# Products with three square matrices over a lane: 512 columns at once in place of two halves of 256

**Trace summary.** One profiled execution on the slowest core, in us unless ns is written; L12 is line 12 of the kernel. 1 busy time (PEld: TensorE's weight loads), 2 busy tenths in 40 slices (PEclk: granted clock), 3 DMA queues, 4 the chain that ended last, 5 costly groups with the idle time before them and its releaser, 6 DMA issues.

```text
span 139.5 us, 3018 instructions; the slowest of 8 cores (138.5 to 139.5 us)
## 1 busy us (share of the span) xinstructions
PE 132.5 (95%) x1072; PEld 129.8 (93%) x1072; DVE 102.5 (73%) x332; ACT 90.8 (65%) x234; POOL 53.7 (38%) x73
## 2 busy tenths in 40 slices
PE   6989999999999999999999999999999999999950
PEld 6879999999999999999999899999999999999930
DVE  0478888699997869587999987384987985612673
ACT  3767799977686789999967833534697475324220
POOL 1000009969542279999324406320110261420241
PEclk9999999999999999999999999999999999999995
DMA  4999500000000510000000000000000000000112
GB/s 127 199 289 276 223 1 5 0 5 0 0 0 5 50 25 0 7 0 0 2 0 5 2 0 0 5 0 0 0 2 5 0 0 5 0 0 0 42 38 75
DMA packets 2991, 4.86 MB, mean 35 GB/s; under 512 B 544, under 2 KB 1312, under 8 KB 2976
## 3 DMA queue, kind: packets, MB, share of 16 engines
q1 hardware_dynamic: 2976, 4.66, 12.4%
HBM read 4.13 MB, written 0.53 MB: 33 GB/s over the span
## 4 chain that ended last, share of the span: by engine, by line
PE 82%; DVE 7%; DMA 4%; ACT 2%; issue 1%; SPq 1%; POOLq 1%; POOL 0%; DVEq 0%
PE bank L666 10%; PE bank L667 10%; PE bank L673 10%; PE bank L650 6%; PE bank L645 6%; PE bank L646 6%; PE bank L640 6%; PE bank L815 5%; DMA At_f<-adjT 4%; PE bank L727 4%; PE bank L762 3%; PE bank L761 3%; PE bank L767 2%; PE bank L803 1%; PE bank L656 1%; PE bank L659 1%
## 5 line engine op out<-in xcount | busy, mean ns | idle before, releaser
L1187 POOL TENSOR_TENSOR rstd<-rstd,neg_half 128x2 f32<-128x2 f32 x16 | 11.2, 699 | 40.0 <-DVE rstd L1092 40.0
L1183 POOL TENSOR_TENSOR t_lo<-hT,t_hi 128x256 fp32r<-128x256 f32 x16 | 11.8, 738 | 31.3 <-ACT t_hi L865 31.3
L666 PE MATMUL bank<-adjT_hi,n_hi 128*128 128x256 f32 x64 | 16.7, 286 | 0.0
L667 PE MATMUL bank<-adjT_lo,n_hi 128*128 128x256 f32 x64 | 16.5, 282 | 0.0
L865 ACT ACTIVATE n_hi<-bank 128x256 fp32r<-128x256 f32 x24 | 9.4, 390 | 8.7 <-PE bank L762 7.8
L673 PE MATMUL bank<-adjT_hi,n_lo 128*128 128x256 f32 x64 | 12.2, 287 | 0.0
L1021 DVE TENSOR_TENSOR n_lo<-bank,n_hi 128x256 fp32r<-128x256 f32 x24 | 10.1, 420 | 2.9 <-ACT n_hi L865 2.6
L666 PEld LDWEIGHTS bank<-adjT_hi,n_hi 128*128 128x128 f32 x64 | 12.1, 189 | 0.1
L667 PEld LDWEIGHTS bank<-adjT_lo,n_hi 128*128 128x128 f32 x64 | 12.2, 190 | 0.0
L645 PE MATMUL bank<-m_hi,w_hi 128*128 128x256 f32 x40 | 11.6, 293 | 0.0
L1021 DVE TENSOR_TENSOR q_lo<-bank,q_hi 128x256 fp32r<-128x256 f32 x24 | 10.1, 419 | 2.0 <-ACT q_hi L865 1.3
(11 more groups left out here) (155 smaller groups left out, 481.0 us busy)
## 6 DMA issues: line engine op xcount, KB each, us to landing
At_f<-adjT SPq DMA_DIRECT2D x4, 256.0 KB, 6.3
A_f<-adj SPq DMA_DIRECT2D x1, 1024.0 KB, 10.9
late_raw<-late_w SPq DMA_DIRECT2D x1, 576.0 KB, 11.5
x_in<-x SPq DMA_DIRECT2D x2, 256.0 KB, 4.8
out<-x_nat SPq DMA_DIRECT2D x4, 128.0 KB, 1.7
w_raw<-w_w SPq DMA_DIRECT2D x1, 384.0 KB, 7.7
dinv_row<-dinv_scratch SPq DMA_DIRECT2D x1, 256.0 KB, 4.9
u_raw<-u_w SPq DMA_DIRECT2D x1, 128.0 KB, 6.6
```

The costliest lines, as they stand in the source:

```text
L666: pe.matmul(b1, n_hi[k][:, c, :], mat_hi[:, c, own], start=start and c == 0, stop=False)
L667: pe.matmul(b1, n_hi[k][:, c, :], mat_lo[:, c, own], start=False, stop=False)
L1183: pool.tensor_tensor(t_lo[k][:, own], hT[u][:], t_hi[k][:, own].bitcast(F32), ALU.subtract)\
L1187: pool.tensor_tensor(rstd[u][:, 1, :], rstd[u][:, 0, :], neg_half[:, 0:HC], ALU.pow)\
```

**Starting point.**

- time, median of 3 (lowest to highest): 141.42 us (141.12 to 141.84)
- profiled execution, its own time: 141.21 us
- span of its slowest core (all cores): 139.5 us (138.5 to 139.5)
- mean granted TensorE clock: 0.990 to 1.000 of full speed
- TensorE matmul busy: 132.5 us, 95%, 1072 records
- VectorE busy: 102.5 us, 73%, 332 records
- ScalarE busy: 90.8 us, 65%, 234 records
- GpSimd busy: 53.7 us, 38%, 73 records
- chain that ended last: TensorE 82%, VectorE 7%, DMA 4%, ScalarE 2%

**Reference program.**

```python
def gated(h):                       # layer 0, five times
    m = adj @ h
    z = sigmoid(m @ w3a.T + m @ w3b.T + h @ u3.T + biases)
    r = sigmoid(m @ w4a.T + m @ w4b.T + h @ u3.T + biases)
    v = tanh(m @ w5a.T + m @ w5b.T + (r * h) @ u5.T + biases)
    return (1 - z) * h + z * v
x = layernorm(x + five_times(gated, x))
x = layernorm(x + relu(chebyshev(x, adj)))     # x1 = adj.T x, x2 = 2 adj.T x1 - x
x = layernorm(x + attention(x, mask=adj))
x = layernorm(x + chebyshev(x, laplacian(adj)))
```

**Patch.** In `A0`, `A`, `XA` and `Z` one matmul now makes all 512 columns of a lane, into the whole bank `bank1` of the lane's first half. The two evictions that follow stay 256 wide, one for each half, and read their part of that bank; both wait for one signal, `mixed`. The products that overwrite the bank (`R w5`, and `Z x` for the second product of a layer) wait for both halves' evictions. `t_f` becomes one buffer per lane, so that `Z x` can also be 512 wide. The timetable's durations are 217 ns for a wide matmul (120 for a narrow one) and 155 for a transpose pair (165 before), and the urgencies of `PLAN` are new.

```diff
-STAGES += [("XA", 1), ("Y", 1), ("Z", 1), ("ZT", 1)]
+STAGES += [("XAW", 1), ("Y", 1), ("ZW", 1), ("ZT", 1)]
 STAGES += [("G", 2), ("S", 0), ("SL", 1), ("VT", 2)]
-STAGES += [("XA", 3), ("Y", 3), ("Z", 3), ("ZT3", 3)]
+STAGES += [("XAW", 3), ("Y", 3), ("ZW", 3), ("ZT3", 3)]
...
-PASS, TURN = 120, 165
+PASS, WIDE, TURN = 120, 217, 155
...
 MIXED_SPLIT = [
-    ("A m_hi", "act", COPY, "m_hi", "bank1"),
-    ("A m_lo", "dve", ELEM, "m_lo", "m_hi"),
+    ("A m_hi", "act", COPY, "m_hi", "mixed"),
+    ("A m_lo", "dve", ELEM, "m_lo", "m_hi@0 m_hi@1"),
 ]
...
+WIDE_KINDS = ("A0", "A", "XAW", "ZW")
...
+def of_lane(i):
+
+    (_, engine, *_), j = LIST[i]
+    return engine == "pe" and STAGES[j][0] in WIDE_KINDS
...
-        for u in range(UNITS):
+        for u in range(0, UNITS, HALVES if of_lane(i) else 1):
...
-        t_f, m_f = per_unit("t_f", [P, HN]), per_unit("m_f", [P, HN])
+        t_f, m_f = per_lane("t_f", [P, N]), per_unit("m_f", [P, HN])
...
+                wide = kind in WIDE_KINDS
+                mixed, nodes_out = (bank1[u][:], slice(0, N)) if wide else (b1, own)
+                both = (k * HALVES, k * HALVES + 1)
...
                 def mix_hi(h, mat_hi, mat_lo, start):
 
                     wait("n_hi", k * HALVES + h)
                     for c in range(h * HC, (h + 1) * HC):
-                        pe.matmul(b1, n_hi[k][:, c, :], mat_hi[:, c, own], start=start and c == 0, stop=False)
-                        pe.matmul(b1, n_hi[k][:, c, :], mat_lo[:, c, own], start=False, stop=False)
+                        pe.matmul(mixed, n_hi[k][:, c, :], mat_hi[:, c, nodes_out], start=start and c == 0, stop=False)
+                        pe.matmul(mixed, n_hi[k][:, c, :], mat_lo[:, c, nodes_out], start=False, stop=False)
...
                     for c in range(h * HC, (h + 1) * HC):
-                        mm = pe.matmul(b1, n_lo[k][:, c, :], mat_hi[:, c, own], start=False, stop=c == C - 1)
+                        mm = pe.matmul(mixed, n_lo[k][:, c, :], mat_hi[:, c, nodes_out], start=False, stop=c == C - 1)
                     if h == HALVES - 1:
-                        mm.then_inc(sig["bank1"][u], 1)
+                        mm.then_inc(sig["mixed" if wide else "bank1"][u], 1)
...
                 if op == "R w5":
...
-                    wait("m_lo")
+                    for unit in both:
+                        wait("m_lo", unit)
...
+                mixed = bank1[k * HALVES][:, own] if wide else b1
...
                 if op == "A m_hi":
-                    wait("bank1")
-                    copy("m_hi", m_hi[u][:], b1)
+                    wait_mixed()
+                    copy("m_hi", m_hi[u][:], mixed)
...
                 if op == "A m_lo":
-                    wait("m_hi")
-                    low("m_lo", m_lo[u][:], b1, m_hi[u][:])
+                    for unit in (k * HALVES, k * HALVES + 1):
+                        dve.wait_ge(sig["m_hi"][unit], at.now("m_hi"))
+                    low("m_lo", m_lo[u][:], bank1[k * HALVES][:, own], m_hi[u][:])
```

More of the change, by code:

```diff
@@ L82 @@
            ("X0 t_lo", "dve", ELEM, "t_lo", "t_hi hT_copied")],
[L83 to L94, removed]
+    "A0": [("A in0", "pe", 2 * WIDE, None, "n_hi@0 n_lo@0"),
+           ("A rest0", "pe", WIDE, None, "=A_in0"),
+           ("A in1", "pe", 2 * WIDE, None, "=A_in0"),
+           ("A rest1", "pe", WIDE, None, "=A_rest0 =A_in1"),
+           ("A in2", "pe", 2 * WIDE, None, "=A_in1 n_hi@1 n_lo@1"),
+           ("A rest2", "pe", WIDE, None, "=A_rest1 =A_in2"),
+           ("A in3", "pe", 2 * WIDE, None, "=A_in2"),
+           ("A last", "pe", WIDE, "mixed", "=A_rest2 =A_in3")] + MIXED_SPLIT,
+    "A": [("A hi0", "pe", 4 * WIDE, None, "n_hi@0 v_tanh"),
+          ("A lo0", "pe", 2 * WIDE, None, "=A_hi0 n_lo@0"),
+          ("A hi1", "pe", 4 * WIDE, None, "=A_hi0 n_hi@1"),
+          ("A last", "pe", 2 * WIDE, "mixed", "=A_lo0 =A_hi1 n_lo@1")] + MIXED_SPLIT,
     "R": [("R u3 hi", "pe", 2 * PASS, None, "n_lo t_hi hT_copied"),
@@ L98 @@
           ("R w4 lo", "pe", PASS, "bank0", "=R_u3_lo =R_w4_hi m_lo"),
-          ("R w5", "pe", W, None, "m_hi m_lo"),
+          ("R w5", "pe", W, None, "m_hi m_lo@0 m_lo@1"),
           ("R r_tanh", "act", BIASED, "r_tanh", "bank0"),
@@ L111 @@
           ("U h_new", "dve", ELEM, "h_new", "v_taken h_kept")],
-    "T": [("T turn", "pe", TURN, "bank0", "=A_last@p h_new"),
+    "T": [("T turn", "pe", TURN, "bank0", "=A_last h_new"),
           ("T n_hi", "act", COPY, "n_hi", "bank0"),
@@ L116 @@
           ("T t_lo", "pool", POOLED, "t_lo", "t_hi")],
-    "TL": [("T turn", "pe", TURN, "bank0", "=A_last@p h_new")] + NORM + NODES_SPLIT + X_TURNED,
+    "TL": [("T turn", "pe", TURN, "bank0", "=A_last h_new")] + NORM + NODES_SPLIT + X_TURNED,
     "XA": [("XA hi0", "pe", 4 * PASS, None, "=X_turn n_hi@0"),
@@ L122 @@
            ("XA m", "act", COPY, "m_copied", "bank1")],
+    "XAW": [("XA hi0", "pe", 4 * WIDE, None, "=X_turn@0 =X_turn@1 n_hi@0"),
+           ("XA lo0", "pe", 2 * WIDE, None, "=XA_hi0 n_lo@0"),
+           ("XA hi1", "pe", 4 * WIDE, None, "=XA_hi0 n_hi@1"),
+           ("XA lo1", "pe", 2 * WIDE, "mixed", "=XA_lo0 =XA_hi1 n_lo@1"),
+           ("XA m", "act", COPY, "m_copied", "mixed")],
     "Y": [("Y", "pe", 4 * FULL, "bank0", "=XA_lo1@p t_copied m_copied"),
@@ L125 @@
           ("Y n_lo", "dve", ELEM, "n_lo", "n_hi")],
-    "Z": [("Z x", "pe", 400, None, "t_copied m_copied"),
+    "Z": [("Z x", "pe", 400, None, "t_copied m_copied@0 m_copied@1"),
           ("Z hi0", "pe", 4 * PASS, None, "=Z_x n_hi@0"),
@@ L131 @@
           ("Z hT", "act", BIASED, "hT_copied", "bank1")],
+    "ZW": [("Z x", "pe", 864, None, "t_copied@0 t_copied@1 m_copied@0 m_copied@1"),
+          ("Z hi0", "pe", 4 * WIDE, None, "=Z_x n_hi@0"),
+          ("Z lo0", "pe", 2 * WIDE, None, "=Z_hi0 n_lo@0"),
+          ("Z hi1", "pe", 4 * WIDE, None, "=Z_hi0 n_hi@1"),
+          ("Z lo1", "pe", 2 * WIDE, "mixed", "=Z_lo0 =Z_hi1 n_lo@1"),
+          ("Z hT", "act", BIASED, "hT_copied", "mixed")],
     "ZT": [("Z turn", "pe", TURN, "bank0", "=Z_lo1@p hT_copied")] + NORM + X_SPLIT,
@@ L196 @@
 QK_UNIT = UNITS - 1
-FIRST_XA = {layer: j for layer in (1, 3) for j, stage in enumerate(STAGES) if stage == ("XA", layer)}
+FIRST_XA = {layer: j for j, (kind, layer) in enumerate(STAGES) if kind in ("XA", "XAW")}
 for layer, lo in [(1, "adj lo"), (3, "lap lo")]:
@@ L222 @@
 PLAN = {
[82 rows of a table removed]
-    23: (80373, 81669, 89385, 90681), 31: (116891, 117291, 125573, 126869), }, "norm moments": {
-    20: (71789, 75378, 81824, 81674), 24: (90708, 87990, 96522, 99113), 28: (107169, 108806, 113649, 118428),
-    32: (129625, 126281, 132942, 132083), }, "norm n_hi": { 20: (74160, 77553, 84936, 84089),
-    28: (109648, 111613, 116035, 120300), }, "norm n_lo": { 20: (74637, 78030, 85458, 84758),
-    28: (110363, 112090, 116512, 120777), }, "norm normed": { 20: (73349, 76818, 84296, 83449),
@@ L310 @@
-    24: (91940, 89222, 97754, 100631), 28: (108956, 110973, 115280, 119660), 32: (130857, 127817, 134507, 133315), },
-    "norm rstd": { 20: (72499, 76088, 82869, 82199), 24: (91210, 88492, 97024, 99901),
-    28: (108184, 109693, 114151, 118930), 32: (130127, 126783, 133777, 132585), }, "norm stats": {
-    20: (71277, 74866, 81289, 80904), 24: (90196, 87478, 96010, 98601), 28: (106657, 108086, 113137, 117916),
-    32: (129113, 125769, 132430, 131571), }, "norm summed": { 20: (70815, 74196, 80569, 80164),
@@ L315 @@
-    24: (89734, 87016, 95548, 97313), 28: (105417, 107319, 112370, 117149), }, "norm var_eps": {
-    20: (72274, 75863, 82101, 81974), 24: (90985, 88267, 96799, 99676), 28: (107959, 109468, 113926, 118705),
-    32: (129902, 126558, 133219, 132360), },
[77 rows of a table added]
+    31: (117227, 0, 124505, 0), }, "norm moments": { 20: (71926, 72866, 80054, 80204),
+    24: (89597, 92024, 96332, 96482), 28: (105165, 109297, 113754, 117345), 32: (126232, 128003, 131125, 131275), },
+    "norm n_hi": { 20: (74870, 75893, 82469, 82981), 28: (107516, 111973, 115626, 119217), }, "norm n_lo": {
@@ new lines @@
+    20: (75347, 76370, 82946, 83646), 28: (107993, 112450, 116103, 119694), }, "norm normed": {
+    20: (74230, 74742, 81829, 82341), 24: (91000, 93256, 97766, 98958), 28: (106636, 111002, 114986, 118577),
+    32: (127491, 129235, 132900, 133412), }, "norm rstd": { 20: (72686, 73576, 80579, 81249),
+    24: (90099, 92526, 96857, 98228), 28: (105667, 110272, 114256, 117847), 32: (126734, 128505, 131650, 132320), },
+    "norm stats": { 20: (70536, 72076, 79284, 79669), 24: (89085, 91512, 95562, 95947),
@@ L318 @@
+    28: (104653, 108785, 113242, 116625), 32: (125720, 126771, 130355, 130740), }, "norm summed": {
+    20: (69866, 71591, 78614, 78949), 24: (88415, 90330, 94892, 94557), 28: (103886, 107545, 112002, 115858), },
+    "norm var_eps": { 20: (72461, 73351, 80354, 80481), 24: (89874, 92301, 96632, 97696),
+    28: (105442, 110047, 114031, 117622), 32: (126509, 128280, 131425, 131552), },
 }
 SHARED_PLAN = {
```

(59 more changed lines are left out.)

**Estimate beforehand.** TensorE was taken to bound the kernel almost throughout. From 141.4 us, 5.1 came off for wide products, 1.2 was added for new gaps and 0.9 for the end: 138.4 us, range 136.8 to 141.0.

**After the run.** Slower: a run takes 1.5% more time than it did.

The changed kernel takes 143.69 us (median; 142.83 to 143.75), where the kernel before takes 141.42: a ratio of 1.0146, 95% interval 1.0111 to 1.0181. It is slower by about 2 us, where 3 us less had been forecast.

A forecast was written before the change was run, and what follows sets the result against it.

The forecast's parts named there:

- the price of a wide product: Products with the three matrices: 512 columns take about 0.216 us against 0.24 for two narrow ones, about 5.1 us saved.
- what lockstep adds along the way: Both halves of a lane ready together, sharing ScalarE and VectorE: 1.2 us of new gaps over nine rounds and the start.
- the lane's chain: Product to product: some 14 steps, about 8.5 us, plus 2.6 us of product, barely fits a round of about 12.5 us.
- the last 7.5 us: End of the kernel: the only stretch said not to be TensorE's own, with 2.38 us busy.
- The end: After the last product: the other half's statistics, moments and ScalarE step come before the second half's, about 0.9 us more.
- `Z x` costs the same wide: `Z x` products in full float: as long wide as in halves, so no gain counted.
- VectorE's and ScalarE's steps keep their durations: Steps in a lane's chain between products: taken at 0.42 to 0.46 us each.
- The other side: Two lots of work: lane's chain outlasts other lane's products, TensorE idles 0.6 us in ten rounds, about 143 us; slower 0.09.

**Why the prediction was wrong.**

**The main cause.** The width is worth little, and what it was bought with costs more. With the products issued 256 wide again, in the changed order and with the changed waits, the kernel takes 145.36 us: the width is worth 1.8 us, and order and lockstep cost 4.0 us against the 141.33 us of the kernel before beside it. The difference is the 2 us or so by which the change is slower. Of the 4.0 us, 2.4 are gaps between TensorE's products behind the first layer, 0.8 a longer end, and most of the rest lies at the start of the core that ends last.

**The step that failed: the price of a wide product.** The prediction took 0.216 us for 512 columns, from the full-float records (0.215 us for 256 columns in what seemed two passes), set it against 0.24 for two narrow products, and had 5.1 us off the path. The trace of the changed kernel shows 0.226 to 0.231 us, and the narrow pair takes 0.237 to 0.240. By the run with the width undone the gain per pair is 7 to 8 ns where 24 were forecast, 1.5 to 1.8 us in all. The error was in the numbers at hand: at 0.42 ns a column, 256 columns take 0.1075 us, so a narrow product of 0.12 us has about 0.0125 us on top of its columns. The prediction gave the wide product its columns alone. With the same 0.0125 us it takes 0.2275, which is what the chain shows, and a pair saves one such share, not two. From 0.119 us at 256 columns and 0.230 at 512 that share comes out as 0.008 us, which agrees with the 7 to 8 ns a pair of the run.

The Trainium skill's page "TensorE: Matmul & The Clock Gate", section "Back-to-back issue gap", gives N / 2.4 + 2.5 ns for an isolated matmul at full clock, an estimate of 109 ns at 256 columns and 216 at 512. By that pair of figures the width would have saved 2 to 3 ns a pair, about half a microsecond, and no forecast of 5 us could have rested on it. The trace has 118 to 120 ns and 226 to 231 ns, so both figures come out low here, and the measured ones decide.

**The step that was under-sized: what lockstep adds along the way.** Forecast were 1.2 us of new gaps over the nine rounds and at the start. From the one `qk_raw` product near 15 us to the last product with the Laplacian the kernel with the width undone takes 120.5 us. The kernel before takes 119.2, but makes nine narrow products, 1.1 us, behind the first of these points that the other makes ahead of it; for the same work it takes 118.1. So 2.4 us of gaps lie there alone, twice what was charged. TensorE's new waits of 0.6 us at 76 us and 0.8 at 100 us make up 1.4 of them, shorter gaps of up to 0.3 us the rest. They are not where they were looked for: within layer 0 TensorE is busy 58.00 of 58.00 us from 16 to 74, and the lane's chain does fit between the other lane's products, as forecast. The gaps lie behind it. At the two long ones one lane has nothing to offer, and the other lane's two halves wait for the same thing at once.

The later beginning cost little by itself. The new order puts ScalarE's t_hi copies ahead of the split of adjT's first chunk, and the first adjT product begins at 7.13 us instead of 6.3. With that order set back alone, it begins at 5.8 to 6.3 us on every core, and yet the median core spans 140.8 us as in the changed kernel; on the core that was read, ScalarE then waits 0.8 and 0.9 us for the later chunks of adjT. The kernel takes 143.01 us, because its slowest core spans 141.2 us in place of 142.0.

**What was not foreseen: half pace on single cores.** The prediction took only the last 7.5 us as not TensorE's own and gave the start no price by itself. TensorE begins every profiled execution at half pace: a record of its first dummy products, 128 columns wide, takes 0.213 us, and 0.11 later on. In the kernel before all eight cores had gone to full pace by 7.4 us. In the changed kernel TensorE idles 0.96 us ahead of the first adjT product. Seven cores came out of that at full pace; on one the next products went at steps of 0.43 us, which is 512 columns at 1.2 GHz, until 10.7 us. The granted clock in the rows reads 1.00 (2.4 GHz) in that stretch all the same, as it does from 1 to 5 us, so the lower level is read from the steps. That core spanned 142.0 us where the others had 140.6 to 141.0, and the slowest core is the metric. With 1.3 us of dummy products in the idle time, all cores of the profiled execution were at full pace by 7.0 us, and the times were 142.8 to 143.3 us. The same page of the Trainium skill, section "What's actually happening", has the clock set by how busy TensorE has been, at 1.2 or 2.4 GHz. The two paces, 0.213 and 0.11 us a record, agree with these two levels; the granted-clock column does not show it here.

**What was right.** The end was forecast 0.9 us longer, since both halves' norms come in a row: it went from about 6.0 us to 6.8, 0.8 us more. With the very last product made for each half apart the end was 6.0 to 6.3 us again. That `Z x` costs the same wide, and that VectorE's and ScalarE's steps keep their durations, held too. The other side was named for a reason that did not come: TensorE idle 0.6 us in each of ten rounds, 143 us. The time was near, but the mechanism of the rounds was not at work.

**The sum as it came out.** On the cores that were at full pace in time the median span went from 139.0 to 140.7 us: 0.1 at the start, 0.9 in the middle (2.4 of gaps less the 1.5 that the width gave back there) and 0.8 at the end, which add up to these 1.7 within their rounding. The slowest core stood 0.5 us above that median before and 1.3 after, another 0.8. With both the dummy products and the apart last product, the kernel took 142.29 us, all cores between 140.1 and 140.5, still 1.0 us above the kernel before, which is about what the middle lost.

**What stays open.** The two middle gaps were not undone singly. That coupling made them is read from the trace and not shown by a run. Making the timetable with 231 ns, as measured, left both as they were, at 144.16 us, so the wrong duration of a wide product did not make them; whether another order of ScalarE could close them while the halves stay coupled was not tried.

The coupling goes further than one signal. The Trainium skill's page "PSUM — Partial Sum Buffer", section "PSUM bank collisions raise a hardware error", says that two engines must not use one bank's same partitions at once, whichever columns they touch. By that rule one half could not be read out while TensorE adds to the other half of the same bank. No run here shows a collision; the apart last product went into two banks.

**What to carry to other kernels.**

When two instructions become one of twice the width, the saving is one share of what a step takes beyond its columns: the wide one keeps the other share, and its columns cost what they did. Where TensorE is full, ask what keeps it full: four staggered units gave the scheduler work at every layer boundary, and two coupled pairs left 0.6 and 0.8 us holes there and a doubled end. When an order is remade for a change, check the first microseconds on every core: TensorE began at half pace here, and on one core of eight, behind 0.96 us of idle time, it came to full pace only at 10.7 us, which cost 1.1 us.

**What the runs showed of the hardware.**

- A product with fp32r operands takes 0.118 to 0.120 us at 256 columns and 0.226 to 0.231 at 512; the records of plain f32 products take 0.215 us at 256 and 0.43 at 512.
- TensorE began every profiled execution at half pace, 0.213 us for a record of 128 columns against 0.11 later. In the kernel before it was at full pace by 7.4 us on all cores. In the changed kernel, with 0.96 us of idle time ahead of the first adjT product, one core of eight stayed at half pace until 10.7 us, and with other edits of this kernel up to three did, while the granted clock in the rows read 1.00 from 1 us on. On the core that was read it cost 1.1 us.
- Once TensorE had already gone up and fell back: on one core of the kernel with the 231 ns timetable, after 1.7 us of idle time, the granted clock in the rows was 0.50 (1.2 GHz) from 7.8 to 11.2 us.
- The four chunks of adjT arrive at different times on the cores: the last one was split from 8.4 us on one core and from 9.7 on another of the same execution, with the start's order set back.
